# A transformer layer on eight cores: every engine's written order replaced by another, and four numbers of the planner

## The chip, the cores and the metric

One Trainium2 chip, eight cores. Each core computes one of eight sequences; nothing passes between cores. The metric is the device time in microseconds (us) of the slowest core; the median of three runs stands for a kernel.

## The reference

`x` is 8 sequences of 1024 rows of 256 numbers, float32. One layer of three parts, each on the normalised input, each added to it:

```
x = x + 0.5 * ffn(layernorm(x))
x = x + attention(layernorm(x))        # 16 heads, causal
x = x + 0.5 * ffn(layernorm(x))
```

`ffn` is `down(silu(gate(x)) * up(x))` with 768 hidden units and integer weights from -127 to 127, scaled by 1/127. In the attention q and k of a head have three numbers each; a score is `scale * q.k + (q.dir)(k.dir)`, and a value has 16 numbers. Both feed-forward parts use the same weights.

## The kernel before

Each engine runs one straight list of steps. The lists are written out by hand as strings in `ORDER` (L163): a word is a kind of step, and `*n` repeats it. `Plan.ordered` (L231) takes the next step of that kind from its queue, so that within a kind the sequence is fixed, and only the interleaving of kinds is in the string. `plan()` (L339) gives every step a cost, the steps that it waits for and the PSUM banks that it takes; from these costs `Plan.run` works out which of the eight banks each step gets. The costs have no other effect on the program: the waits between engines are semaphores that the step itself needs.

A core's 1024 rows are 8 tiles of 128. A feed-forward part or normalisation runs on tiles 0 to 3, then 4 to 7 (numbers 0 and 1) ahead of the attention; behind it come the attention's three row ranges, tiles 0 to 3, 4 and 5, 6 and 7, as feed-forward parts 2, 3 and 4. The attention has 12 units: range r and group g of four heads make unit 4r + g. The kinds that the texts name:

- TensorE: XT (transposes of the normalised input), G and U (gate and up product: four matmuls of 128x512 or 128x256, L1221), D (down product, four matmuls of 128x256, L1334), QK and V (L1221), RR (rows of q and k picked out for unit groups, L1357), MX and MXK (scores for the maxima and their causal mask, L1385 and L1253), S and SK (the same scores again, transposed, for the exponentials), PV (probabilities by values, L1431), MT, OT, TO (transposes), WO (output projection, L1442). U.2.5 is the up product of feed-forward part 2, last block (blocks count from 0); MX.11.3.3 is unit 11, bank-load 3, head 3, the last of all.
- VectorE: ST, AG, NO (statistics, their mean and variance, the normalisation), XL, HM, HA (parts of the feed-forward part), XW (a weight piece's largest value), FA and FR (flag), ID (two small identity tiles), FOLD, Q1, RW (q and k rows copied), MR (row maximum of a score bank, L1171), MB, RC and ON (reciprocal and scaling of the attention's output), RE and WR (the additions to x).
- ScalarE: HW (a weight piece to float), XC, SI (silu or tanh), HH (the high part of a product), Q0, Q2, VC, RW, EX (exponential of a score bank, L1014), MC, O, TC.
- GpSimd: RS (reciprocal square root), HL (the low part, L896), FILL, PK (the table that RR uses, L873), LOW (a small memset, when no weight is large), Q3 (third part of q and k, L902), MP.
- SyncE issues the DMAs; its list and the sizes of the loads stay as they are.

S, MX, SK and MXK are matmuls of 30 or 32 rows and run in four row groups at once; PV runs in four column groups; all others fill the array. `Plan` charges 100 ns (DRAIN) when one way of tiling follows another.

The branch: the kernel has two complete programs for TensorE, one of which treats the case of large integer weights. XW finds each piece's largest value, FA (L1046) compares them, the matmul FS (L1313) sums the comparison over the partitions, FR (L1050) takes the maximum, and TensorE reads it into a register and branches (BR). Ahead of BR, seven of the first products run but for their last matmul (`PREFIX`: four G and three U); the last matmuls run behind it. `X_LANDS` and the line with 7300.0 tell the planner when x and the weight pieces land.

Every MX takes a bank that MR must read, and every S one that EX must read, before TensorE can use it again; so TensorE, VectorE and ScalarE hold one another by the eight banks. MP.a needs the last MR of unit a; MT.a, MC.a and the S of unit a follow it.

```python
        for word in ORDER[engine].split():
            kind, _, times = word.partition("*")
            out += [next(queues[kind]) for _ in range(int(times or 1))]
```

Of the kernel before, what the change touches and what calls it, by code (L numbers as in the profile page):

```python
# [17 lines left out]
CHUNK = 512  # L18
# [19 lines left out]
PREFIX = (4, 3)  # L38
X_LANDS = (3900.0, 4900.0)
# [61 lines left out]
FETCH = {key: "LW" for key in (("x", 0), ("x", 1), *WEIGHTS, ("x", 2), ("x", 3))}  # L101
# [56 lines left out]
def columns(pieces):  # L158
# [24 lines left out]
    ),  # L183
    "scalar": (
# [6 lines left out]
    ),  # L191
    "vector": (
# [1313 lines left out]
```

## Time and profile before

| | |
|---|---|
| median of three runs | 207.78 us (207.54 to 207.94) |
| the profiled execution | 207.9 us |
| its span, slowest core (core 2) | 205.9 us (others 205.1 to 205.7) |
| TensorE matmul busy | 198.0 us, 96% |
| VectorE busy | 167.3 us, 81% |
| ScalarE busy | 138.0 us, 67% |
| GpSimd busy | 61.5 us, 30% |
| granted TensorE clock | 1.000 (the higher level), 0.999 on core 5 |

The span runs from the first to the last instruction of the slowest core; the time of the execution is 2.0 us longer. Busy time counts an instruction from its start to its end, and of two that overlap once. A matmul's end is modelled. A row of a timeline has the start in us from the span's start, the duration in us, the engine, the line, the operation, what it writes and reads, the number of instructions merged, and in brackets the idle time of the engine ahead of it and what ended it.

### The profile page before, as it was taken

The page shows a single profiled execution, that of the slowest core. Times are in us where ns is not written, and L with a number is a line of the kernel's source. Part 1 is how long each engine was busy: PE and PEld are TensorE (multiplying, and loading weights), DVE is VectorE, ACT ScalarE, POOL GpSimd, SP SyncE. Part 2 cuts the span into 40 slices and gives each one's busy share as a digit, 9 for nine tenths or more (in the row PEclk, how much of TensorE's full clock was granted, in tenths as well). Part 3 has the DMA queues.
Part 4 walks back from the last instruction along what each step waited for, and adds up shares of the span by engine and source line. Part 5 has one row for each costly group of instructions (what it writes and reads, how often), then busy time and mean ns, then how long its engine had stood idle before and what let it go on. Part 6 is the DMA issues. An engine that isn't in the chain of part 4 may idle for free.

```text
span 205.9 us, 6317 instructions; the slowest of 8 cores (205.1 to 205.9 us)
## 1 busy us (share of the span) xinstructions
PE 198.0 (96%) x2453; PEld 134.9 (66%) x2453; DVE 167.3 (81%) x397; ACT 138.0 (67%) x292; POOL 61.5 (30%) x128
## 2 busy tenths in 40 slices
PE   7897999999999999999999999999999999999993
PEld 2465898668756856446566466555566467779992
DVE  3796988358999999999999999999989881226772
ACT  2354942581258769888858979777798977872850
POOL 7503885796140411011010311001041421225400
PEclk9999999999999999999999999999999999999999
DMA  5876000000000432200000000000000000000212
GB/s 150 265 253 181 3 2 0 2 5 0 0 3 3 120 89 87 90 4 0 3 0 3 5 5 0 3 0 3 3 0 3 0 6 3 0 3 0 76 57 80
DMA packets 6342, 7.78 MB, mean 38 GB/s; under 512 B 1768, under 2 KB 3912, under 8 KB 6312
## 3 DMA queue, kind: packets, MB, share of 16 engines
q1 hardware_dynamic: 6312, 7.35, 11.6%
q8 instruction: 22, 0.36, 0.7%
q14 instruction: 8, 0.07, 0.1%
HBM read 5.10 MB, written 2.04 MB: 35 GB/s over the span
## 4 chain that ended last, share of the span: by engine, by line
PE 86%; DVE 6%; DMA 3%; issue 2%; ACT 1%; SPq 0%; DVEq 0%
PE banks L1221 26%; PE banks L1431 17%; PE banks L1385 13%; PE banks L1334 12%; PE banks L1253 5%; PE banks L1442 4%; DVE maxima L1171 4%; DMA w_f<-w_gate 3%; PE banks L1300 2%; PE banks L1408 2%; PE banks L1357 1%; PE banks L1416 1%; PE banks L1396 1%; PE banks L1399 1%; DVE x_lo L1112 1%
## 5 line engine op out<-in xcount | busy, mean ns | idle before, releaser
L1014 ACT ACTIVATE probs<-banks 128x512 f32<-128x512 f32 (+1 forms) x160 | 79.6, 566 | 15.9 <-PE banks L1253 8.3
L1171 DVE TENSOR_REDUCE maxima<-banks 128x1 f32<-128x512 f32 (+3 forms) x128 | 67.2, 578 | 2.5 <-PE banks L1253 1.3
L1221 PE MATMUL banks<-x_hi,w_hi 128*128 128x512 f32 (+1 forms) x120 | 41.5, 367 | 0.5 <-DVE x_lo L1112 0.5
L1221 PE MATMUL banks<-x_lo,w_hi 128*128 128x512 f32 (+1 forms) x120 | 39.3, 349 | 1.3 <-issue 1.3
L1431 PE MATMUL banks<-probs,v_aug 128*32 128x256 f32 (+3 forms) x576 | 38.6, 385 | 0.1
L1385 PE MATMUL banks<-k_rows,q_rows 30*128 30x512 bf16 (+3 forms) x192 | 35.5, 327 | 0.0
L896 POOL TENSOR_TENSOR h_lo<-h_sb,h_hi 128x512 fp32r<-128x512 f32 (+1 forms) x24 | 27.3, 1153 | 22.3 <-ACT h_hi L971 22.1
L1385 PE MATMUL banks<-q_rows,k_rows 30*128 30x256 bf16 (+3 forms) x288 | 33.4, 272 | 0.2
L1171 DVE TENSOR_REDUCE maxima_own<-banks 128x1 f32<-128x256 f32 (+2 forms) x64 | 27.1, 477 | 1.4 <-PE banks L1253 1.0
L1253 PE MATMUL banks<-edges,steps 32*128 32x32 bf16 (+1 forms) x704 | 27.9, 180 | 0.0
L963 ACT ACTIVATE act_sb<-banks 128x512 f32<-128x512 f32 (+1 forms) x30 | 15.1, 514 | 16.7 <-PE banks L1221 16.2
L1221 PEld LDWEIGHTS banks<-x_hi,w_hi 128*128 128x128 f32 x120 | 22.7, 189 | 5.2 <-DVE x_lo L1112 1.2
L1221 PEld LDWEIGHTS banks<-x_lo,w_hi 128*128 128x128 f32 x120 | 22.7, 189 | 4.0 <-issue 1.7
L1253 PEld LDWEIGHTS banks<-edges,steps 32*128 32x128 bf16 x704 | 22.7, 92 | 3.2 <-issue 0.5
L1334 PE MATMUL banks<-w_hi,h_hi 128*128 128x256 f32 x96 | 24.7, 293 | 0.0
L1131 DVE TENSOR_TENSOR h_sb<-act_sb,banks 128x512 f32<-128x512 f32 (+1 forms) x30 | 17.0, 575 | 8.5 <-PE banks L1221 5.2
L1334 PE MATMUL banks<-w_hi,h_lo 128*128 128x256 f32 x96 | 23.7, 282 | 0.0
L1431 PEld LDWEIGHTS banks<-probs,v_aug 128*32 128x32 f32 x576 | 14.9, 109 | 12.1 <-issue 3.2
L1385 PEld LDWEIGHTS banks<-q_rows,k_rows 30*128 30x128 bf16 x288 | 11.3, 92 | 13.0 <-ACT probs L1014 3.6
L1334 PEld LDWEIGHTS banks<-w_hi,h_hi 128*128 128x128 f32 x96 | 18.3, 190 | 1.3 <-issue 1.1
L1385 PEld LDWEIGHTS banks<-k_rows,q_rows 30*128 30x128 bf16 x192 | 11.7, 91 | 11.1 <-issue 3.6
L919 POOL CAST max_parts<-maxima_all 128x8 bf16<-128x8 f32 x8 | 1.8, 219 | 56.2 <-DVE maxima_all L1178 56.2
(98 smaller groups left out, 258.8 us busy)
## 6 DMA issues: line engine op xcount, KB each, us to landing
x<-x_in SPq DMA_DIRECT2D x4, 256.0 KB, 6.1
rows_dram<-qk_parts SPq DMA_DIRECT2D x6, 144.0 KB, 2.4
w_f<-w_gate SPq DMA_DIRECT2D x3, 256.0 KB, 6.7
w_f<-w_up SPq DMA_DIRECT2D x3, 256.0 KB, 6.9
w_f<-w_down SPq DMA_DIRECT2D x3, 256.0 KB, 7.9
out<-x SPq DMA_DIRECT2D x3, 256.0 KB, 2.6
q_rows<-rows_dram SPq DMA_DIRECT2D x4, 128.0 KB
k_rows<-rows_dram SPq DMA_DIRECT2D x4, 128.0 KB
```

Of the source, the lines that this page charges most:

```text
L896: nc.gpsimd.tensor_tensor(h_lo[:, m, 0:n], h_sb[:, m % 3, 0:n], h_hi[:, m, 0:n], ALU.subtract).then_inc(hlo_done, 1)
L963: nc.scalar.activation(act_sb[:, m % 3, 0:w], bank(("G", q, m))[:, 0:w], f, scale=s).then_inc(act_done, 1)
L1014: nc.scalar.activation(probs[:, unit % PROBS, j, 0:n], bank(("S", a, u, j))[:, 0:n], ACT.Exp).then_inc(exp_done, 1)
L1131: nc.vector.tensor_tensor(h_sb[:, m % 3, 0:w], act_sb[:, m % 3, 0:w], bank(("U", q, m))[:, 0:w], ALU.mult).then_inc(h_done, 1)
L1171: last = nc.vector.tensor_reduce(to, bank(("MX", a, u, j))[:, o:o + n], AX_X, ALU.max)
L1221: op = nc.tensor.matmul(to, stationary, moving, start=(first and k == 0), stop=(last and k == len(ops) - 1))
L1253: last = nc.tensor.matmul(blocks[:, masks[0]:masks[-1] + 1:every, cols], steps[r, int(of_s), step, :], edge, start=False, stop=(step == HP ...
L1300: last = nc.tensor.transpose(bank(("XT", l, kc, s))[:, i * P:(i + 1) * P], xn[l % 2][:, i, kc * P:(kc + 1) * P], ident[:, :])
L1334: last = nc.tensor.matmul(to, stationary, moving, start=(m == 0 and n == 0 and (i == 2 * h or q == NQ - 1)), stop=(m == MH - 1 and n == le ...
L1385: op = nc.tensor.matmul(bank(key)[:, o:o + width], stationary, moving, start=(n == 0), stop=last)
L1431: last = nc.tensor.matmul(bank(("PV", a, 0))[ROWS * j:ROWS * (j + 1), f:f + n], v_aug[:, t, g * HPG + j, :], probs[:, (E0[a] + u) % PROBS, ...
L1442: last = nc.tensor.matmul(bank(("WO", r, h, 0))[:, i * C:(i + 1) * C], o_c[:, kc, at:at + P], w_o[:, kc, :], start=(kc == 0 and i == 0), s ...
```

## The change

Four numbers of the planner change: `X_LANDS` is set to 4000 and 5700 ns, the other loads are taken to land 800 instead of 900 ns apart, the step from FR to the branch is given 850 ns of lag on FR's side, and BR's own cost falls from 1100 to 350 ns on top of the seven last matmuls. The strings of TensorE, ScalarE, VectorE and GpSimd are replaced by others of the same words in the same numbers; SyncE's stays. The instructions are the same; their interleaving on four engines and the banks that they get are others. FS comes ahead of the seventh opening product, and one ST comes between FA and FR.

```diff
@@ -36,7 +36,7 @@
 PROBS = 4
 BANKS = 8
 PREFIX = (4, 3)
-X_LANDS = (3900.0, 4900.0)
+X_LANDS = (4000.0, 5700.0)
 BY_TANH = (False, False, True, True, False)
 PIECES = 3
 WARMING = (12, 3, 4, 4)
@@ -162,44 +162,45 @@
 ORDER = {
     "tensor": (
-        "WU*2 XT*2 WU XT*2 WU G*2 U*2 G*2 U FS BR U G U XT G U D*2 XT D*6 G D*4 G U*2 G U G XT*2 G QK G U*3 "
-        "RR*2 D*2 MX*3 MXK*3 MX D*3 MX MXK MX*3 MXK*3 D*4 MX*2 MXK MX*2 MXK*3 D*3 RR V RR V MXK MX*4 MXK*4 "
-        "RR*2 XT*2 MT RR*2 S MX SK S SK S MXK MX SK MXK MX MXK MX MXK QK S MX MXK MX MXK S SK MX SK MX MXK MX "
...
-        "U MX S*2 MX U MX S*2 MX G OT S MX MT G MX S MX S PV S MX SK*2 S PV MX*3 S MXK SK MXK SK PV S MX "
-        "MXK*2 S*2 PV MX*3 MXK S MXK*2 TO G S*3 MX*2 MXK MX WO OT WO S*3 MX U G MT MX S*3 SK S SK U*2 MX*2 "
-        "S*3 SK*2 S PV*2 S*3 MX S MX PV MX*2 MXK*2 S*2 PV MX*2 S MXK*2 S U PV S*2 MX*2 MXK MX*2 MXK*2 S MXK "
-        "PV S*3 SK*4 XT*2 D*2 OT G MT D*2 S*4 PV*2 D TO S*4 U G D*3 S*4 D U PV S*4 SK*4 PV*3 G OT*2 G WO TO G "
-        "U WO U D*2 U D*2 G U XT*2 D*3 G*3 U*2 G*2 U*2 D U D G U D*6"
+        "WU*2 XT*2 WU XT*2 WU G*2 U G*2 U FS U BR U G*2 U*2 D*3 XT*2 D*4 G D*5 G*2 U*3 G XT*2 U QK G D G D U "
+        "RR*2 U MX*2 MXK*2 MX MXK MX MXK D*3 MX*3 MXK MX MXK*3 D RR D RR D*3 MX*4 MXK*4 D RR D RR V MX*2 MXK "
+        "MX MXK*2 RR V MX*2 MXK MX MXK MT RR XT*2 MXK MX S SK MX MXK S SK MXK V MX*3 MXK MX S MXK MX SK MX "
...
+        "MX*2 MXK S MXK S PV*2 MX*2 S*2 MXK MX*2 S MXK*3 G OT U MX MXK S*3 G S MX*3 PV S*2 SK*2 S MX PV S "
+        "SK*2 MX*2 MT WO TO S*2 MX*2 PV MX*2 MXK*2 S*2 PV MX*2 MXK S*2 MXK WO OT MX*2 MXK S MXK S PV MX MXK "
+        "MX S MXK S*3 U S*3 SK S SK*3 PV MT D TO S*4 PV*2 S*4 D*2 XT D XT D*2 S*4 D G D*2 S*4 SK*4 PV*4 OT U "
+        "OT G D U TO WO*2 G U G D G*2 U*2 D*2 U XT*2 D*3 G*2 U*2 G D U G*2 U G U*2 D*7"
     ),
     "scalar": (
-        "LA XC HW XC*3 HW*5 SI HW SI*2 HH SI HH HW HH HW HH SI XC SI XC HH*2 SI*3 HH*2 XC*2 SI Q0 SI Q2 SI "
-        "HH*3 RW HH VC RW VC RW XC*2 MC RW EX*7 Q0 EX Q2 VC EX MC VC EX*10 O EX MC EX*10 O EX*4 MC EX*7 O EX "
...
-        "TC EX*5 SI EX MC SI EX*7 O EX TC EX SI EX HH EX*3 HH EX*2 MC SI EX*6 HH EX*8 O EX*4 HH EX XC*2 EX*3 "
-        "MC EX*2 SI EX O EX TC HH EX SI EX*11 O HH SI*2 HH*2 TC SI HH SI HH XC*2 TB HH*2 SI*3 HH SI HH SI "
-        "HH*2 SI HH*2"
+        "LA XC*2 HW XC*2 HW*5 SI*3 HH*2 HW SI HH SI*2 HH HW XC*2 HH*2 HW SI*2 HH XC*2 HH SI*2 Q0 Q2 HH SI*2 "
+        "HH RW HH*2 RW*2 VC*2 MC RW XC*2 EX*2 VC EX Q0 EX Q2 EX*2 MC VC EX*12 O EX*2 MC EX*10 MC EX*3 O EX*8 "
...
+        "TC EX*4 HH EX*2 XC EX O XC EX*7 SI EX*2 O TC HH SI*4 HH SI HH*2 XC*2 TB SI HH SI HH SI HH*2 SI*3 "
+        "HH*4"
     ),
     "vector": (
-        "WM ST*2 AG ST*2 NO AG NO XW NO*2 XL XW XL*3 XW*7 FA FR ST*2 AG ST*2 NO AG NO HM NO*2 HM*3 ID HM XL "
-        "HM XL FOLD RE*2 ST*3 AG ST HM AG NO HM NO*3 HM Q1 HM*2 RW HM MR*9 RE*2 ST*3 AG MR ST MR AG NO RW "
-        "NO*2 MR NO MR*4 RW*2 MR*10 Q1 MR*23 RC MR ON MR*10 RC MR*2 ON MR MB MR*8 RC MR ON MB MR*9 RC MR*2 ON "
...
-        "HA WR RC MR HM ST ON ST MR HA HM*2 AG MR*6 NO MR*2 HM NO MR*4 MB XL*2 RC ON HA HM HA HM RC ON RC HA "
-        "ON HA HM HA WR ST*2 AG HM NO*2 HA XL*2 HM*2 RE*2 HM*3 HL*3 HM*2 RE HL HM HL*2 RE*2"
+        "WM ST*2 AG ST*2 NO AG NO XW NO*2 XL*2 XW XL*2 XW*7 FA ST FR ST AG NO*2 ST*2 ID AG HM*2 NO HM*2 NO "
+        "HM*2 XL*2 FOLD RE ST*2 AG RE ST*2 NO AG NO HM NO*2 HM Q1 HM*3 RW HM MR*7 RW MR*5 RE*2 ST*3 AG ST MR "
+        "AG MR*2 NO*4 MR*2 RW MR*3 RW MR*8 Q1 MR*22 RC MR ON MR*11 MB MR*7 RC MR*4 RC MB ON*2 MR*8 RC MR*2 ON "
...
+        "HM MR*7 HA RC HM ON MR*2 MB MR*4 HA MR*7 WR RC MR ON MR*3 MB ST*2 HM AG NO*2 XL*2 RC*2 ON*2 HA HM HA "
+        "WR HM ST*2 AG HA*2 HM NO*2 HA HM*2 HA HM XL*2 RE HM*2 HL RE HM HL HM*2 HL*3 HM RE HL RE*2"
     ),
     "gpsimd": (
-        "TR RS*4 HL*6 FILL RS*2 PK HL LOW HL Q3 HL*4 RS*2 MP*2 Q3 MP*5 RS MP RS MP*3 HL*3 RS MP HL*6 RS HL*3"
+        "TR RS*4 HL*6 FILL RS*2 HL PK HL Q3 HL*4 LOW MP RS*2 MP Q3 MP*6 RS*2 MP*2 HL*3 MP*2 HL*2 RS HL*2 RS "
+        "HL*5"
     ),
...
 
     issued, landed = 740.0, [*X_LANDS] + [
-        7300.0 + 900.0 * n for n in range(len(FETCH) - 2)]
+        7300.0 + 800.0 * n for n in range(len(FETCH) - 2)]
...
         add("vector", ("XW", *key), 600, after=loaded)
     add("vector", ("FA",), 120, after=[("XW", *key) for key in WEIGHTS])
     add("tensor", ("FS",), 60, after=[("FA",)], banks=1)
-    add("vector", ("FR",), 120, after=[("FS",)], frees=[(("FS",), None)])
-    add("tensor", ("BR",), 1100 + 0.25 * sum(PREFIX) * (1.68 * CHUNK + 58), after=[("FR",)] +
+    add("vector", ("FR",), 120, after=[("FS",)], frees=[(("FS",), None)], lag=850.0)
+    add("tensor", ("BR",), 350 + 0.25 * sum(PREFIX) * (1.68 * CHUNK + 58), after=[("FR",)] +
         [(kind, 0, m) for kind, n in zip("GU", PREFIX) for m in range(n)])
```

## Rows read from the trace of the kernel before

**Rows 1.** The page's chain that ended last, by engine
```profile
PE 86%; DVE 6%; DMA 3%; issue 2%; ACT 1%; SPq 0%; DVEq 0%
```

**Rows 2.** Stretches: length, busy us (count) of each engine, clock, DMA share, GB/s
```profile
47.25:168.07 120.82, 120.42 (x1866) 73.86 (x1865) 116.45 (x270) 91.51 (x191) 22.10 (x60) 1.00 0.06 18
168.07:202.30 34.23, 34.23 (x364) 29.91 (x361) 16.08 (x46) 22.49 (x57) 9.93 (x15) 1.00 0.07 25
```

**Rows 3.** Waits from 46 to 168 us: us in total, times, longest
```profile
PEld banks L1385 <- DVE maxima L1171: 6.3, 15, 0.8
...
PEld banks L1385 <- ACT probs L1014: 5.8, 15, 0.8
```

**Rows 4.** Timeline at the branch; the last row is core 6
```profile
15.46 0.17 DVE L1046 TENSOR_SCALAR above<-int_max 128x9 f32<-128x9 f32 x1
...
16.34 0.20 PE L1313 MATMUL banks<-above,ones 128*1 128x9 f32 x2
...
16.57 0.15 DVE L1050 TENSOR_REDUCE flag<-banks 1x1 int32<-1x9 f32 x1 [0.94 <-PE banks L1313]
...
17.88 1.87 PE L1221 MATMUL banks<-x_lo,w_hi 128*128 128x512 f32 x7 [1.34 <-issue]
...
16.00 0.17 DVE L1046 TENSOR_SCALAR above<-int_max 128x9 f32<-128x9 f32 x1
```

**Rows 5.** Timeline of GpSimd from 30 to 60 us
```profile
35.88 0.11 POOL L873 MEMSET pads<- 128x13 f32 x1
...
40.29 1.29 POOL L896 TENSOR_TENSOR h_lo<-h_sb,h_hi 128x512 fp32r<-128x512 f32 x1
...
43.38 1.17 POOL L902 TENSOR_TENSOR qk_parts<-qk_rest,qk_parts 128x512 bf16<-128x512 f32 x1
```

**Rows 6.** Timeline: ID's casts, GpSimd beside them, a NO in PK's time
```profile
22.53 3.81 POOL L896 TENSOR_TENSOR h_lo<-h_sb,h_hi 128x512 fp32r<-128x512 f32 x3 [0.17 <-ACT h_hi L971]
...
23.10 0.82 DVE L1071 CAST ident_bf<-ident 128x128 bf16<-128x128 f32 x1
...
24.02 1.14 DVE L1077 CAST ident_q<-ident 128x108 bf16<-128x108 f32 x1
...
35.84 0.78 DVE L1103 TENSOR_SCALAR xn<-x,mv,rstd 128x256 f32<-128x256 f32 x1
```

**Rows 7.** Timeline of VectorE from 154 to 170 us
```profile
154.67 0.42 DVE L1088 BATCH_NORM_STATS2 stats<-x 128x6 f32<-128x256 f32 x1
...
158.45 0.24 DVE L1095 BATCH_NORM_AGGREGATE mv<-stats 128x2 f32<-128x6 f32 x2
...
163.26 0.41 DVE L1103 TENSOR_SCALAR xn<-x,mv,rstd 128x256 f32<-128x256 f32 x1
163.58 1.28 DVE L1171 TENSOR_REDUCE maxima_own<-banks 128x1 f32<-128x512 f32 x2
164.85 0.69 DVE L1131 TENSOR_TENSOR h_sb<-act_sb,banks 128x512 f32<-128x512 f32 x1
...
169.60 0.21 DVE L1185 RECIPROCAL inverse<-banks 128x8 f32<-128x8 f32 x1 [0.30 <-PE banks L1408]
169.84 0.29 DVE L1197 TENSOR_TENSOR o_rows<-banks,inverse 128x128 f32<-128x128 f32 x1
```

**Rows 8.** Timeline of TensorE: U.2.5 between two strips, and OT.9
```profile
163.45 0.50 PE L1221 MATMUL banks<-x_hi,w_hi 128*128 128x512 f32 x1
163.79 0.39 PE L1221 MATMUL banks<-x_lo,w_hi 128*128 128x512 f32 x1
...
164.25 0.39 PE L1221 MATMUL banks<-x_lo,w_hi 128*128 128x512 f32 x1
164.57 1.07 PE L1431 MATMUL banks<-probs,v_aug 128*32 128x256 f32 x16
...
169.18 0.38 PE L1408 MATMUL banks<-ident,o_t 128*128 128x128 f32 x2
```

**Rows 9.** Timeline of ScalarE from 168 to 184 us
```profile
180.15 1.64 ACT L1014 ACTIVATE probs<-banks 128x384 f32<-128x384 f32 x4 [0.53 <-PE banks L1253]
```

28 rows, old and new, of the table ORDER are left out of this document.

## The prediction

> **What bounds the kernel now.** I read the page's busy times and its chain first, then stretches, then waits, then timelines. The chain that ended last is TensorE for 86% of the span, VectorE for 6% and waits for nothing shown 2% [rows 1]. The reader is to see that TensorE's busy share says little here: row-tiled and column-tiled matmuls of the attention are booked as busy while they wait for one another. Stretches tell more. From VectorE's first row maximum (47.25 us) to its last (168.07 us) VectorE works 116.45 of 120.82 us, so it idles 4.37 us only; from there to TensorE's last matmul TensorE works 34.23 of 34.23 us, VectorE 16.08 [rows 2]. So there are three stages: a head of 47.25 us; a middle that VectorE sets, because every score tile must pass its maximum; and a tail that TensorE sets. In the middle TensorE is the one that is held: its weight loads for scores wait 6.3 us for maxima that have not yet emptied a bank and 5.8 us for exponentials [rows 3]. A matmul that the change moves inside the middle is therefore worth nothing by itself; what counts is how much VectorE work stands ahead of the last maximum, how much TensorE work stands behind it, and when the first maximum starts.
>
> **Head, the branch.** Nothing is added or removed anywhere: the kernels issue the same instructions, and only orders and planner numbers differ. Before, TensorE runs all seven opening products and then the flag's matmul FS at 16.34, although its input was ready at 15.63; the flag's maximum FR starts at 16.57 and ends at 16.72; the first matmul behind the branch starts at 17.88, that is 1.16 us after FR [rows 4]. The change puts FS ahead of the seventh product, three matmuls of 0.23 us each [rows 8], 0.69 us. FS then starts at about 15.75 and FR at about 16.05, when one ST that the change puts ahead of it (0.42 us [rows 7]) is done. FR ends at 16.2, and the branch is passed 1.16 us later, at 17.4, the 0.69 us of matmuls long done. That is 0.5 us earlier. On core 6 the input of FS is ready only at 16.17 [rows 4], since weights landed late there; such a core gains 0.1 us at most.
>
> **Head, ID.** ID (three small VectorE operations) moves from between HM.0.3 and HM.0.4 to ahead of HM.0.0. The rows show its two casts at 0.82 and 1.14 us, 2.0 us in all, while GpSimd subtracts in the same time; NO, too, takes 0.78 us in PK's time, and 0.41 us elsewhere [rows 6, 7]. At the new place GpSimd has nothing to do. Bounds for ID there: 0.6 us (three times the 0.21 us of RC, the shortest row at hand [rows 7]) and 2.1 us. I take 0.6, because these tiles are a quarter of a maximum's and the 2.0 us came beside a busy GpSimd. The Trainium skill (SBUF — State Buffer, Who interferes with whom) states it so: a cast may hold the port pair that VectorE shares with GpSimd, and the one that comes second blocks until the first ends. At the old 2.1 us the following holds. Three ST, two AG, two NO and a wait for GpSimd's RS, some 3.2 us, follow FR at 16.2, then ID, so HM.0.0 starts at 21.5. HM, its cast on ScalarE (taken as long as an HM) and GpSimd's subtraction (3.81 us for three [rows 6]) end at 24.2. TensorE is through seven closing matmuls and five products at 17.4 + 1.6 + 4.6 = 23.6 and stands 0.6 us: the whole branch gain is lost. That is a rival below.
>
> **Head, up to the first maximum.** The first maximum needs q and k rows, these need Q3 on GpSimd, and GpSimd is a solid chain before it: PK from 35.88, HL.1.0 from 40.29, LOW and HL.1.1, Q3 from 43.38 [rows 5]. The change runs HL.1.0 ahead of PK and LOW later. LOW's 0.5 us leaves the chain, but HL.1.0 must now wait for its input, which I work out to about 36.4 us, against PK's start at 35.88. The chain ends about where it did: Q3 at 43.2 to 43.4. Behind it HM.1.5 is put behind U.1.5, now the last product ahead of MX.0: it ends near 47.2, and MR.0.0.0 follows. So the 0.5 us of the branch mostly vanish in front of Q3. I take -0.2 us for the start of the first maximum, between -0.5 (all of the branch) and +0.6 (ID at its old price, and its delay handed on through the subtractions on GpSimd).
>
> **Middle.** Work of VectorE ahead of the last maximum: ST.5.0, ST.5.1, AG.5.0, NO.5.0, NO.5.1 and HM.2.5 go behind it, RC.9 and ON.9 come ahead of it; all else keeps its side. Two neighbours overlap by 0.09 us (NO's row is 0.41 and the next starts 0.32 us after it), so by rows less that overlap [rows 7]: two ST 0.66, AG 0.15, two NO 0.64, HM 0.60, in all 2.05; against it RC 0.21 and ON 0.29, which stood alone, 0.50. Net -1.55 us. VectorE's idle time I leave at 4.37 us [rows 2]. For a fall: the TensorE order gives VectorE's units less of a head start and the waits for banks should shrink. For a rise: the same fact, when TensorE comes late. Bounds: -2.2 (half gone) and +2.0 (worked out below).
>
> **Tail.** Behind MX.11.3.3 TensorE gets U.2.5 (four matmuls, 0.92 us; 1.12 with the turn into full mode and out of it) and four S strips that run together, about 0.2 us; OT.9 (two transposes, 0.3 us at most) goes ahead, and there is one stretch less. From U.2.5 a turn costs 0.1 us: its first matmul and its last take 0.34 and 0.32 us from start to start, the two between them 0.46 [rows 8]. Sum +0.7 us (0.92 + 0.2 - 0.3 - 0.1). The D.2 products, XT.5 and G.3.0 slide further back, but stay in the tail on either side, and they fill it as before. ScalarE gets the two XC.5 and EX.10.3.3 between MC.11 and EX.11.3.3 and loses SI.3.1, so two operations more, at most 0.41 us each by an EX, as XC.5 is shorter; it idled 0.53 us just ahead of EX.11.3.0 [rows 9]. That covers it but for 0.3 us, which I leave out; without the cover it would be 0.8 us.
>
> **Sum.** -0.2 - 1.55 + 0 + 0.7 = -1.05 us. The profiled execution took 207.9 us (span 205.9, and 2.0 around it), 0.1 over the median of 207.78 us. I take the same step from the median: 206.7 us. A measurement of this kernel can tell about 0.2% (0.4 us) from no change.
>
> **Rivals.** (a) VectorE idles less. For it: the 6.3 us for which TensorE waits for maxima [rows 3] show that score tiles come too early, so banks are full of them; the change sets MX later against MR. Half of 4.37 us gone gives 207.78 - 1.05 - 2.2 = 204.5 us. Against it: those idle pieces fall where TensorE was late, not early. (b) TensorE's own sequence is the bound in the middle too, and its waits don't shrink. Then moved VectorE work is worth nothing. The order has 147 stretches of one tiling mode against 144; the row's price of a turn is 0.1 us [rows 8], so +0.3, and with the head's -0.2 it gives 207.9 us: no change. The Trainium skill (TensorEngine Tiling (Array Packing), Key Properties) says that changing the tiling mode drains TensorE; by that rule each added turn speaks against this change, as the 0.1 us do. (c) Slower: VectorE starves ahead of unit 11. The change puts G.2.5, U.2.2, U.2.3, U.2.4, OT.8 and five S strips ahead of MX.11.0.0. The four products are 3.7 us [rows 8], and OT.8, the strips and the turns about 1.1 us; VectorE gets three HM, HA.2.4 (as an HM), RC.8 and ON.8 ahead of MR.11.0.0, 2.9 us [rows 7]. It decides if TensorE then issues MX.11.0.0 after VectorE has finished its earlier work; VectorE stands for up to 4.8 - 2.9 = 1.9 us there, say 2.0,, the last maximum and all behind it move, and the time is 207.78 - 1.05 + 2.0 = 208.7 us. Against it: TensorE had waited on banks for long stretches ahead of this. (d) ID keeps its old price: the first maximum starts 0.6 us later instead of 0.2 us earlier, which gives 207.5 us. (e) The change does not do what it says: flag and landings save nothing, since the slowest core decides and its weights may be late as on core 6. The head's -0.2 falls away: 206.9 us, part of the forecast.
>
> **How the numbers follow.** Forecast with (e) 0.44, range of its own 205.9 to 207.3; (a) 0.12; (b) 0.20; (c) 0.16; (d) 0.08. Faster by over 0.2%: 0.43 + 0.12 + 0.04 of (b) + 0.03 of (d) = 0.62. Slower: 0.15 of (c) and 0.03 of (b) = 0.18. The rest, 0.20, is within it. The range leaves out the farther half of (a) and the upper edge of (c): 205.1 to 208.4 us.
>
> **What would show it.** In the profile after: FS near 15.75 and the first matmul behind the branch near 17.4; ID's casts under 0.5 us together; MR.0.0.0 at 47.0 to 47.2; VectorE busy about 114.9 us between first and last maximum and idle near 4.4; the last maximum ending near 166.3; TensorE solid from there for 34.9 us. It is wrong if VectorE's idle time in the middle moves by over 1 us, if a gap opens ahead of MR.11.0.0, or if TensorE has gaps in the tail.

## The result, and the profile after

The changed kernel takes 209.68 us (median of the runs made beside runs of the kernel before; 209.41 to 209.78), the kernel before 207.78 us (207.54 to 207.94). The ratio is 1.009, with a 95% interval of 1.0078 to 1.0102: slower by 1.9 us, where 206.7 was forecast in a range up to 208.4. The profiled execution took 209.53 us and its slowest span is 207.4 us, against 207.9 and 205.9 before. All cores moved, the fastest from 205.1 to 206.8:

```profile
core 1: 207.4 us, clock 1.000
...
core 6: 206.8 us, clock 1.000
```

The chain that ended last, by engine, is the answer to [rows 1]: POOL is new in it.

```profile
PE 83%; POOL 6%; DVE 5%; issue 3%; ACT 1%; POOLq 0%; DVEq 0%
```

The timeline at the branch, core 1, against [rows 4] (the lines stand one lower in this kernel, L1314 is L1313 of before). FS starts at 15.78 instead of 16.34, FR at 16.01 instead of 16.57, the first matmul behind the branch at 17.22 instead of 17.88:

```profile
15.46 0.17 DVE L1047 TENSOR_SCALAR above<-int_max 128x9 f32<-128x9 f32 x1
15.54 0.42 DVE L1089 BATCH_NORM_STATS2 stats<-x 128x6 f32<-128x256 f32 x1
...
15.78 0.20 PE L1314 MATMUL banks<-above,ones 128*1 128x9 f32 x2
...
16.01 0.15 DVE L1051 TENSOR_REDUCE flag<-banks 1x1 int32<-1x9 f32 x1
...
17.22 0.95 PE L1222 MATMUL banks<-x_lo,w_hi 128*128 128x512 f32 x3 [0.36 <-issue]
```

ID's casts, 0.82 and 1.14 us beside GpSimd in [rows 6], at their new place:

```profile
19.18 0.21 DVE L1072 CAST ident_bf<-ident 128x128 bf16<-128x128 f32 x1
...
19.49 0.22 DVE L1078 CAST ident_q<-ident 128x108 bf16<-128x108 f32 x1
```

GpSimd from 34 to 48 us, against [rows 5]. HL.1.0 now runs from 35.94 and PK from 37.29; a second HL follows, then Q3 at 42.95 instead of 43.38:

```profile
35.94 1.41 POOL L897 TENSOR_TENSOR h_lo<-h_sb,h_hi 128x512 fp32r<-128x512 f32 x1 [0.50 <-ACT h_hi L972]
37.29 0.10 POOL L874 MEMSET pads<- 128x13 f32 x1
...
41.70 1.29 POOL L897 TENSOR_TENSOR h_lo<-h_sb,h_hi 128x512 fp32r<-128x512 f32 x1
42.95 1.17 POOL L903 TENSOR_TENSOR qk_parts<-qk_rest,qk_parts 128x512 bf16<-128x512 f32 x1
```

The two stretches of [rows 2], cut at the first maximum, the last maximum and TensorE's last matmul (length; busy us and count of PE, PEld, DVE, ACT, POOL; clock; DMA):

```profile
47.03:167.05 120.02, 119.23 (x1823) 72.71 (x1822) 114.84 (x266) 90.74 (x189) 21.23 (x59) 1.00 0.06 18
167.05:203.50 36.45, 36.45 (x405) 31.52 (x404) 18.39 (x51) 23.51 (x59) 10.74 (x17) 1.00 0.05 20
```

VectorE works 1.61 us less in the middle (116.45 to 114.84), almost exactly the 1.55 forecast, and idles 5.18 us instead of 4.37. Its last maximum ends a microsecond earlier. But the stretch behind it grew from 34.23 to 36.45 us, not to 34.9.

The next table is made from the timelines: start of TensorE's first score matmul (MX.0.0.0), end of the last maximum, start of TensorE's last matmul, and span, all in us. The two TensorE columns are means of the six cores whose matmul records are complete, the other two are means of all eight cores. Two kernels that share their orders up to a point agree up to that point within 0.2 us, most within 0.1, so tenths can be read here. The exception is e3_from_unit8, whose core 0 fell 2.1 us behind the others ahead of its first score matmul; its row leaves that core out. A stretch is a run of one way of tiling in the order, a turn is the change from one stretch to the next, and a strip is one of the score matmuls (MX, S) that run in row groups.

| kernel | stretches | first MX | last maximum ends | last matmul | span | time |
|---|---|---|---|---|---|---|
| before | 144 | 46.66 | 168.02 | 202.16 | 205.50 | 207.78 |
| after | 147 | 46.27 | 166.75 | 203.20 | 207.06 | 209.68 |
| e1_head | 144 | 46.32 | 167.79 | 201.94 | 205.22 | 207.65 |
| e2_to_unit8 | 149 | 46.34 | 168.72 | 202.89 | 206.15 | 208.76 |
| e3_from_unit8 | 142 | 46.65 | 166.66 | 203.04 | 206.87 | 209.36 |
| v_less | 144 | | 167.99 | 202.12 | 205.39 | 207.68 |
| end_before | 147 | 46.34 | 166.75 | 202.62 | 205.82 | 208.47 |
| fewer_turns | 143 | 46.33 | 167.75 | 203.56 | 206.98 | 209.67 |
| fs_early | 144 | 45.98 | 167.35 | 201.47 | 204.82 | 207.13 |

MX.11.3.3, the last score matmul for a maximum, starts at 165.77 before and at 165.59 after (same means). That is the number the forecast lacked: the last maximum moved by 1.3 us, TensorE by 0.2.

### The profile page after: what moved, and what is told of

The parts are those of the page before. It is cut to its first block, busy times and chain, and to the rows that moved or that the text cites. A ratio compares the mean times of both kernels' runs of the same rounds, so it can differ in the third digit from the quotient of the medians.

```text
span 207.4 us, 6317 instructions; the slowest of 8 cores (206.8 to 207.4 us)
## 1 busy us (share of the span) xinstructions
PE 199.7 (96%) x2453; PEld 135.5 (65%) x2453; DVE 166.3 (80%) x397; ACT 138.0 (67%) x292; POOL 61.4 (30%) x128
## 4 chain that ended last, share of the span: by engine, by line
PE 83%; POOL 6%; DVE 5%; issue 3%; ACT 1%; POOLq 0%; DVEq 0%
PE banks L1222 23%; PE banks L1432 16%; PE banks L1386 14%; PE banks L1335 11%; PE banks L1254 6%; PE banks L1443 4%; PE banks L1409 2%; DVE maxima L1172 2%; PE banks L1301 2%; PE banks L1358 1%; PE banks L1397 1%; POOL pick L886 1%; PE banks L1417 1%; POOL h_lo L897 1%; DVE x L1152 1%
## 5 line engine op out<-in xcount | busy, mean ns | idle before, releaser
L1386 PE MATMUL banks<-k_rows,q_rows 30*128 30x512 bf16 (+3 forms) x192 | 36.0, 328 | 0.5 <-DVE maxima L1172 0.5
L897 POOL TENSOR_TENSOR h_lo<-h_sb,h_hi 128x512 fp32r<-128x512 f32 (+1 forms) x24 | 27.5, 1162 | 22.6 <-ACT h_hi L972 22.4
L1386 PE MATMUL banks<-q_rows,k_rows 30*128 30x256 bf16 (+3 forms) x288 | 34.0, 273 | 0.1
L1254 PE MATMUL banks<-edges,steps 32*128 32x64 bf16 (+1 forms) x704 | 27.4, 180 | 0.0
L1254 PEld LDWEIGHTS banks<-edges,steps 32*128 32x128 bf16 x704 | 22.2, 92 | 4.6 <-issue 1.1
L1132 DVE TENSOR_TENSOR h_sb<-act_sb,banks 128x512 f32<-128x512 f32 (+1 forms) x30 | 17.0, 574 | 6.0 <-PE banks L1222 3.1
L972 ACT CAST h_hi<-h_sb 128x512 fp32r<-128x512 f32 (+1 forms) x30 | 15.8, 537 | 7.1 <-DVE h_sb L1132 7.1
```

The source lines that it names most:

```text
L897: nc.gpsimd.tensor_tensor(h_lo[:, m, 0:n], h_sb[:, m % 3, 0:n], h_hi[:, m, 0:n], ALU.subtract).then_inc(hlo_done, 1)
L972: nc.scalar.copy(h_hi[:, m, 0:w], h_sb[:, m % 3, 0:w]).then_inc(hhi_done, 1)
L1132: nc.vector.tensor_tensor(h_sb[:, m % 3, 0:w], act_sb[:, m % 3, 0:w], bank(("U", q, m))[:, 0:w], ALU.mult).then_inc(h_done, 1)
L1254: last = nc.tensor.matmul(blocks[:, masks[0]:masks[-1] + 1:every, cols], steps[r, int(of_s), step, :], edge, start=False, stop=(step == HP ...
L1386: op = nc.tensor.matmul(bank(key)[:, o:o + width], stationary, moving, start=(n == 0), stop=last)
```

## Experiments

Theory A: TensorE's own sequence is the bound nearly everywhere, and the changed order gives it more turns, unevenly spread strips and new waits; VectorE's 1.6 us were slack. Rival B, the prediction's own picture: VectorE sets the middle, and the loss lies where it is starved. Theory C, beside either: the outputs at the end are issued later and get in each other's way.

**Where the loss sits.** Three kernels join the two sets of strings at a point: every step that stands ahead of the cut keeps the one kernel's order on all engines, the rest follows in the other's.

```diff
 e1_head, tensor (kernel after up to MX.0.1, then before)
-"... U FS BR U G U XT G U D*2 XT D*6 ... RR*2 D*2 MX*3 MXK*3 MX D*3 ..."
+"... FS U BR U G*2 U*2 D*3 XT*2 D*4 ... RR*2 U MX*2 MXK*2 MX MXK MX MXK ..."
 e2_to_unit8: after up to PV.5.0 on TensorE and MR.8.0.0 on VectorE, then before
 e3_from_unit8: before up to PV.4.2 on TensorE and ST.4.2 on VectorE, then after
```

> The changed kernel up to its first score matmul for a maximum, the kernel before behind it. Theory A (TensorE's own sequence is the bound everywhere; the head brings what its first score matmul gains, 46.66 to 46.27 us on the mean of the cores): 0.2 to 0.4 us under the kernel before, 207.4 to 207.6. Rival B (the head's gain is lost in front of VectorE's first maximum, which starts at 47.0 instead of 47.25): 207.6 to 207.8, not to be told from no change. If the loss sits in the head after all, over 208.

> The changed kernel up to unit 8's first score matmul, the kernel before behind it. Theory A (TensorE has gained 0.5 us of waits by the start of PV.4 and loses it, with 0.5 of structure, behind it): 207.3, so 0.3 to 0.6 under the kernel before. Rival B (VectorE sets the middle): what VectorE gained by the first maximum of unit 8 counts, and that one starts 1.0 us later in the changed kernel (114.8 against 113.8): 208.3 to 208.8.

> The kernel before up to unit 8's first score matmul, the changed kernel behind it. Theory A: the whole loss is here, 209.8 to 210.3. Rival B (loss ahead of unit 8): 207.2 to 208.2. If gains and losses add, this run's step and that of the other half sum to +1.9 us.

Measured: e1_head 207.65 us, ratio 0.9998 (0.9969 to 1.0026); e2_to_unit8 208.76, 1.0051 (1.0023 to 1.0078); e3_from_unit8 209.36, 1.0077 (1.0051 to 1.0104). In the traces a gain of the head is there and is carried to the end (last matmul -0.22, span -0.28), but the timing can't tell it from nothing. Each half of the changed order alone loses: 1.0 and 1.6 us. Theory A put the whole loss behind unit 8 and is wrong on that: e2 fell into the rival's window, which was read from the first maximum of unit 8, and e3 into neither. The two don't add to 1.9. A cut makes a seam of its own, which may be why: e2 has 149 stretches, more than either kernel.

The starts show where e2's loss enters (means, against the kernel before). At MX.8.0.0 TensorE is 0.34 us late, but VectorE is already 1.0 us late at MR.8.0.1; at MX.8.3.3 TensorE is 0.73 us late too, and it stays so to the last matmul. Between MR.0.0.0 and MR.8.0.0 VectorE idles 2.5 us in e2 and 2.6 in the changed kernel, where it idles 1.5 before. So ahead of unit 8 the new order leaves VectorE short of work by about 1 us, and the reading is that TensorE pays for it in unit 8.

The planner's four numbers are no likely cause. Worked out with the planner, they alone give only two of the 466 steps that take banks another predecessor there, both among the opening products, and e1_head has them and loses nothing. No run changes them alone.

**Which engine is the bound.** Four kernels add some work to one engine of the kernel before, two take some away: v_less leaves out half the columns of six VectorE steps, t_less half the matmuls of four products, so both compute something else. No order is touched.

```diff
 v_early, v_late (vector loop; v_late: MR.9.1.0, MR.10.0.0, MR.10.2.0)
+    if (kind, *k) in (('MR', 3, 0, 0), ('MR', 4, 1, 0), ('MR', 5, 1, 0)):
+        nc.vector.tensor_reduce(int_max[:, 0:1], x[:, 0:2, :]..., AX_X, ALU.max)
 t_early (OT)
-    for i in range(cols_of(4 + a // NG) // P):
+    for i in [*range(cols_of(4 + a // NG) // P)] * (2 if a in (0, 1, 2, 3) else 1):
 t_late (G, U)
+    for _ in range(2 if key in (('G', 2, 0), ('G', 2, 1), ('G', 2, 2), ('G', 2, 3)) else 0):
+        multiply(bank(key)..., products(kind, q, m, exact)[:1], True, True)
 v_less (HA and HM)
-    w = cols_of(norm_of(q))
+    w = cols_of(norm_of(q)) // (2 if q == 2 and m < 3 else 1)
 t_less (G.2.0 to G.2.3)
+    ops = ops[:2]
```

> The kernel before with three maxima of 128x512 added on VectorE (into a tile nobody reads any more), ahead of MR.3.0.0, MR.4.1.0 and MR.5.1.0; some 0.6 us each, 1.8 us in all. If VectorE sets the middle up to unit 8: +1.5 to +1.8 us, 209.3 to 209.6. If TensorE's own sequence does: 0 to +0.3, 207.7 to 208.1.

> The same three maxima on VectorE ahead of MR.9.1.0, MR.10.0.0 and MR.10.2.0 (1.8 us in all). If VectorE sets the middle to its last maximum, as the prediction had it: +1.5 to +1.8 us, 209.3 to 209.6. If TensorE's own sequence is the bound from unit 8 on: 0 to +0.3, 207.7 to 208.1.

> The kernel before with every transpose of OT.0 to OT.3 issued twice: 16 more on TensorE between 80 and 102 us, some 1.6 to 1.9 us in all. If VectorE sets the middle there, the waits for banks swallow it: 0 to +0.4, 207.7 to 208.2. If TensorE is the bound: +1.6 to +1.9, 209.4 to 209.7.

> The kernel before with two more 128x512 matmuls at the start of G.2.0 to G.2.3 (their result is overwritten): eight of 0.23 us between 127 and 142 us, 1.8 us in all. If VectorE sets the middle to its last maximum: 0 to +0.5, 207.8 to 208.3. If TensorE's own sequence is the bound from unit 8 on: +1.6 to +1.9, 209.4 to 209.7.

> The kernel before, in which HA.2.0 to HA.2.2 and HM.2.0 to HM.2.2 work on 256 of their 512 columns (the other half of these hidden units is left as it was, so the third feed-forward part is wrong in those columns). It takes some six times 0.27 us = 1.6 us of VectorE work out of the stretch from 130 to 155 us, about what the change took out of it (1.61), and nothing of TensorE's. The prediction's step (VectorE's work ahead of its last maximum counts in full): -1.6 us, 206.1 to 206.3. If TensorE's own sequence is the bound from unit 8 on: 0 to -0.4, 207.3 to 207.8.

> The kernel before, in which G.2.0 to G.2.3 leave out two of their four matmuls (the terms of the second half of the inner dimension), eight of 0.23 us, 1.84 us between 127 and 142 us. If TensorE's own sequence is the bound: -1.2 to -1.8 us, 205.9 to 206.5. If VectorE sets the middle: 0 to -0.4, 207.3 to 207.8. If both are close to the bound, between: taking from one alone then brings little, adding to either costs nearly all.

| kernel | work added | time | ratio (95%) |
|---|---|---|---|
| v_early | VectorE +1.8 us, 74 to 93 us | 209.15 | 1.0081 (1.0048 to 1.0114) |
| v_late | VectorE +1.8 us, 129 to 146 us | 208.43 | 1.0026 (1.0003 to 1.0048) |
| t_early | TensorE +1.7 us, 80 to 102 us | 209.37 | 1.0072 (1.0050 to 1.0093) |
| t_late | TensorE +1.84 us, 127 to 142 us | 209.81 | 1.0094 (1.0069 to 1.0119) |
| v_less | VectorE -1.1 us, 130 to 155 us | 207.68 | 1.0000 (0.9988 to 1.0011) |
| t_less | TensorE -1.84 us, 127 to 142 us | 206.94 | 0.9965 (0.9951 to 0.9980) |

The added maxima took 0.68 us each (v_late, its group by line: ns min/median/max, first and last start):

```profile
L1035 DVE TENSOR_REDUCE int_max<-x x3: 675/681/689, 129.2 to 146.1; 128x1 f32<-128x512 f32 x3
```

Three of them less the 0.09 us by which neighbours overlap are 1.8 us. TensorE's added work costs all of itself in either place (1.6 of 1.7 us and 2.1 of 1.84). VectorE's costs 1.4 of 1.8 us early and 0.7 of 1.8 late. All four additions missed the windows of their expectations, VectorE's two by falling between them. Taken away, VectorE's work brings nothing. One window of 127 to 158 us, the kernel before (core 2) above, v_less (core 0) below:

```profile
127.00:158.00 31.00, 31.00 (x421) 18.70 (x413) 29.55 (x59) 24.85 (x53) 4.48 (x11) 1.00 0.01 2
```

```profile
127.00:158.00 31.00, 31.00 (x419) 18.68 (x411) 28.44 (x58) 24.74 (x53) 4.44 (x11) 1.00 0.01 2
```

VectorE is busy 1.11 us less (not the 1.6 of the expectation), and nothing else changes: MR.10.0.0 starts at 137.85 instead of 137.88, the last maximum ends at 167.99 instead of 168.02. All the freed time is idle. VectorE's work behind unit 8, taken away alone, is worth 0.0 ± 0.25 us. t_less shows the other side: of 1.84 us taken from TensorE 0.8 come back. What holds the other 1.0 us is not shown. VectorE is the candidate: its idle time between its first and its last maximum falls from 4.33 to 3.88 us (means). So behind unit 8 TensorE is the bound, and VectorE stands close behind: v_late's last matmul comes 0.76 us later for 1.8 us of work, so about 1.0 us was slack. Ahead of unit 8 added work counts on both engines, which fits e2's loss; what taking work away there would bring was not tried.

**The price of a turn.**

```diff
 four_turns, tensor
-"... PV.10.2 PV.10.3 D.2.2.0 TO.2.0 ... PV.11.1 PV.11.2 PV.11.3 ... U.3.3 D.2.4.1 ..."
+"... PV.10.2 D.2.2.0 PV.10.3 TO.2.0 ... PV.11.1 D.2.4.1 PV.11.2 PV.11.3 ... U.3.3 ..."
```

> The kernel before with D.2.2.0 put between PV.10.2 and PV.10.3, and D.2.4.1 between PV.11.1 and PV.11.2: the same matmuls, four changes of the way of tiling more (148 stretches), in the part where TensorE has no waits. At the 0.1 us a turn of the prediction: +0.4 us, 208.1 to 208.3. If a turn hides behind other work: 207.7 to 207.9. If moving D.2.2.0 makes a bank late: up to 208.8; the trace tells that from the turns.

Measured: 208.99 us, 1.0057 (1.0040 to 1.0074), 1.2 us over the kernel before and so above the 0.4 us of the turns. TensorE's timeline, the kernel before (core 2) and then four_turns (core 0); from PV.10.2's start to TO.2.0's the same matmuls run:

```profile
171.67 1.72 PE L1431 MATMUL banks<-probs,v_aug 128*32 128x256 f32 x32
173.32 0.38 PE L1334 MATMUL banks<-w_hi,h_hi 128*128 128x256 f32 x1
...
173.90 0.38 PE L1416 MATMUL banks<-ident,o_rows 128*128 128x128 f32 x2
```

```profile
171.57 1.07 PE L1431 MATMUL banks<-probs,v_aug 128*32 128x256 f32 x16
172.57 0.39 PE L1334 MATMUL banks<-w_hi,h_hi 128*128 128x256 f32 x1
...
173.24 0.86 PE L1431 MATMUL banks<-probs,v_aug 128*32 128x256 f32 x16
174.03 0.44 PE L1416 MATMUL banks<-ident,o_rows 128*128 128x128 f32 x2
```

2.23 us become 2.46: 0.12 us for each of the two turns. At PV.11 the mean of the cores from PV.11.1 to G.3.2 grows from 2.61 to 3.33 us with D.2.4.1's 0.48 in it, the same 0.12 a turn. The other 0.8 us came with the moved steps: the strips S.11.1 last 0.69 instead of 0.34 us, and where D.2.4.1 was taken out from between U.3.3 and D.2.5.0 nothing came earlier, OT.11 to G.4.0 taking 9.24 instead of 9.28 us although 0.48 us of work had gone. So the turn is priced right, and what a moved step covered or delayed can cost more than its turns.

**The end.**

```diff
 e4_early_out, tensor and vector (kernel after)
-"... G.4.4 U.4.3 G.4.5 U.4.4 U.4.5 D.3.5.0 D.4.0.0 ..."
+"... G.4.4 U.4.3 U.4.4 D.3.5.0 G.4.5 U.4.5 D.4.0.0 ..."
-"... RE.2.0.0 HM.4.0 HM.4.1 HL.4.0 RE.2.1.0 ... HL.4.4 HM.4.5 RE.3.0.0 HL.4.5 ..."
+"... RE.2.0.0 RE.2.1.0 HM.4.0 ... HM.4.3 RE.3.0.0 HM.4.4 HL.4.2 HM.4.5 HL.4.3 ..."
 end_before: after up to G.4.1 on TensorE, TB on ScalarE and NO.6.0 on VectorE,
 then the end of before on all three (GpSimd's order is the same)
```

> The changed kernel with four steps of the end put earlier as the kernel before has them: TensorE runs D.3.5.0 ahead of G.4.5 and U.4.5 (and behind U.4.4), VectorE runs RE.2.1.0 ahead of HM.4.0, RE.3.0.0 ahead of HM.4.4, and HM.4.5 ahead of HL.4.3. The outputs of ranges 0 and 1 are then issued 2 to 3 us earlier. Theory C (the last outputs share queues with a late 256 KB output, which costs 0.3 to 0.6 us behind TensorE's end): 209.1 to 209.4 against 209.68. If the output's place costs nothing: 209.6 to 209.8. If VectorE then holds TensorE: up to 210.

> The changed kernel up to G.4.1 on TensorE, and from there the end of the kernel before on TensorE, ScalarE and VectorE. TensorE's last matmul should stay where it is in the changed kernel (203.3 us from the span's start), and the outputs of ranges 0 and 1 are issued some 2 to 3 us earlier. If the late outputs cost what the changed kernel has more behind TensorE's end (0.5 us): 209.1 to 209.3 against 209.68. If they cost nothing: 209.6 to 209.8.

Measured: e4_early_out 209.85 us, 1.0102 (1.0068 to 1.0135), no gain; end_before 208.47, 1.0040 (1.0025 to 1.0056), 1.2 us under the changed kernel. The end alone makes 1.2 of the 1.9 us, far more than was expected of it: the expectation was that TensorE's last matmul would stay where it is, and it comes 0.58 us earlier. The traces show two parts.

First, the outputs. VectorE's last instruction ends at 202.99 before, 203.96 after, 204.43 in e4, 203.43 in end_before (means), and from there to the span's end it takes 2.51, 3.10, 2.73 and 2.39 us. The DMA issues (KB each, median us from issue to landing), after and then end_before:

```profile
out<-x SPq DMA_DIRECT2D x2, 128.0 KB, 2.5
```

```profile
out<-x SPq DMA_DIRECT2D x2, 128.0 KB, 1.9
```

In the changed kernel range 1's 256 KB are issued at 202.3, right behind RE.3.0.0, and have landed at 204.4 (core 1), while the two last outputs of 128 KB are issued at 203.9 and 204.3. In the kernel before they have landed at 201.6, a microsecond before the last two are issued (202.7 and 203.1, core 2). On the mean of the cores range 1 is issued at 199.5 in before, 199.9 in end_before, 200.3 in e4 and 202.1 after, and but for the first two the end grows with it: 0.6 to 0.7 us from either of these to the last. Why, is not shown. That the outputs meet is the reading, and it can't be all of it: in e4 range 1 has landed 1.7 us before the last two are issued, and the end is still 0.2 to 0.3 us longer than in before and end_before. e4 brings part of the gain (3.10 to 2.73), but loses it on TensorE: U.4.5, then HM.4.5 and HL.4.5 come 0.4 to 0.5 us later, and D.4.5.0 waits for HL.4.5 (its start goes from 202.84 to 203.31).

Second, VectorE comes late to XL.6. VectorE's timeline of the changed kernel, core 1 (L1104 is NO, L1132 HM, L1113 XL), and GpSimd's beside it (L897 is HL):

```profile
189.47 1.74 DVE L1104 TENSOR_SCALAR xn<-x,mv,rstd 128x256 f32<-128x256 f32 x2
...
191.46 0.74 DVE L1132 TENSOR_TENSOR h_sb<-act_sb,banks 128x256 f32<-128x256 f32 x2
...
192.62 0.42 DVE L1132 TENSOR_TENSOR h_sb<-act_sb,banks 128x256 f32<-128x256 f32 x1
192.96 0.75 DVE L1113 TENSOR_TENSOR x_lo<-banks,x_hi 128x256 fp32r<-128x256 f32 x2
```

```profile
189.56 1.49 POOL L897 TENSOR_TENSOR h_lo<-h_sb,h_hi 128x256 fp32r<-128x256 f32 x2
192.39 0.74 POOL L897 TENSOR_TENSOR h_lo<-h_sb,h_hi 128x256 fp32r<-128x256 f32 x1 [1.33 <-ACT h_hi L972]
```

The same two NO in the kernel before, where GpSimd has nothing to do then, and in end_before (core 1), where two other steps stand between them:

```profile
190.06 0.74 DVE L1103 TENSOR_SCALAR xn<-x,mv,rstd 128x256 f32<-128x256 f32 x2 [0.73 <-POOL rstd L831]
```

```profile
189.54 0.99 DVE L1104 TENSOR_SCALAR xn<-x,mv,rstd 128x256 f32<-128x256 f32 x1
...
191.11 0.40 DVE L1104 TENSOR_SCALAR xn<-x,mv,rstd 128x256 f32<-128x256 f32 x1
...
192.38 0.76 DVE L1113 TENSOR_TENSOR x_lo<-banks,x_hi 128x256 fp32r<-128x256 f32 x2 [0.54 <-ACT x_hi L955]
193.05 0.74 DVE L1132 TENSOR_TENSOR h_sb<-act_sb,banks 128x256 f32<-128x256 f32 x2
```

Two NO take 1.74 us beside HL.3.1 and HL.3.2 and 0.74 alone: 1.0 us of VectorE, in a place where XL.6.1.0 and with it G.4.0 wait for it. But end_before gives back only 0.4 of that, for its NO.6.0 still stands beside HL.3.1 (0.99) and only NO.6.1 runs alone (0.40). It also runs two HM, 0.33 us each from start to start, behind XL.6 instead of ahead of it. XL.6.0.0 so starts at 192.06 instead of 192.68 (means), and 0.54 us of idle are left ahead of it. No run tells the share of the slow NO from that of the two HM. TensorE's row there, after and then end_before, from the transposes of XT.6 to G.4.0's first matmul:

```profile
191.59 0.77 PE L1301 MATMUL banks<-ident,xn 128*128 128x128 f32 x4
...
193.18 0.39 PE L1335 MATMUL banks<-w_hi,h_hi 128*128 128x256 f32 x1
...
193.85 0.36 PE L1222 MATMUL banks<-x_hi,w_hi 128*128 128x256 f32 x1
```

```profile
191.55 0.60 PE L1301 MATMUL banks<-ident,xn 128*128 128x128 f32 x4
...
193.43 0.28 PE L1222 MATMUL banks<-x_hi,w_hi 128*128 128x256 f32 x1
```

On the mean G.4.0 starts at 193.66 after and at 193.14 in end_before, and the last matmul follows by 0.58. No single gap of TensorE is over 0.2 us, and the view of waits lists none there; only the starts of two kernels side by side show them. The Trainium skill (SBUF — State Buffer, Who interferes with whom) says that VectorE in its two-port modes and GpSimd contend for one port pair, and that the one that issues first has it while the other blocks. That they hinder each other agrees with the 1.74 us against 0.74, and with ID. Who blocks does not read off the starts: NO.6.0 began at 189.47, 0.09 us ahead of HL.3.1, and is the one that took longer, while HL.3.1 and HL.3.2 took 1.49 us together and HL.3.3 alone 0.74.

**What is left, and two that went wrong.** end_before's last matmul still comes 0.46 us later than that of before, although its first score matmul comes 0.32 earlier.

```diff
 fewer_turns, tensor (end_before): WO.0.1.0 ahead of MX.7.0.1, G.2.5 ahead of MX.10.3.3
-"... TO.0.1 MX.7.0.1 MX.7.0.2 WO.0.1.0 ... U.2.4 MX.10.3.3 MXK.10.3.3 S.9.2.0 S.9.2.1 S.9.2.2 G.2.5 ..."
+"... TO.0.1 WO.0.1.0 MX.7.0.1 MX.7.0.2 ... U.2.4 G.2.5 MX.10.3.3 MXK.10.3.3 S.9.2.0 S.9.2.1 S.9.2.2 ..."
 best1, tensor (e1_head): PV.11.0 behind S.11.3 and SK.11.3
 best2: best1, and PV.10.1 behind S.10.3 and SK.10.3
```

> The changed kernel with the end of the kernel before (208.47 us, span 205.8 on the mean of the cores), in which WO.0.1.0 comes ahead of MX.7.0.1 and G.2.5 ahead of MX.10.3.3: the same matmuls in 143 stretches instead of 147. If the turns are what the changed order lacks: at 0.11 us each -0.44 us, span 205.3 to 205.5, time 207.9 to 208.1. If the strips that now come 1.0 us later starve VectorE and that counts: 208.5 to 209.2, and VectorE is idle ahead of MR.7.0.1 or MR.10.3.3.

> The new head on the kernel before (span 205.2), with PV.11.0 put behind the strips of S.11.3: one stretch less, and the exponentials of unit 11's last load start up to 1.0 us earlier, where ScalarE idled 0.53 us. If a turn costs 0.11 us and the waits behind PV.11 shrink: -0.1 to -0.4, span 204.8 to 205.1, 207.2 to 207.5. If S.11.3 has to wait for banks: span 205.2 to 205.8.

> The same, and PV.10.1 put behind the strips of S.10.3 as well: one more stretch less. If only the turn counts: 0.1 us under best1. If S.10.3 has to wait for ScalarE to empty its banks: 0.2 to 1.0 us over best1.

Measured: fewer_turns 209.67 us, 1.0103 (1.0072 to 1.0133); best1 208.21, 1.0027 (1.0014 to 1.0039); best2 208.93, 1.0060 (1.0047 to 1.0074). Each has fewer stretches than the kernel that it was made from (end_before 208.47 us, e1_head 207.65, best1), and each is slower than it. fewer_turns is slower than its expectation allowed at all. In it, 0.7 us of the loss is there at MX.8.0.0; VectorE idles 0.70 us ahead of MR.7.0.1 and 0.81 ahead of MR.11.1.0, where end_before has none and 0.43. In best1 the exponentials of S.11.3 start only 0.26 us earlier than in e1_head, not 1.0: the strips wait for banks, which PV.11.0 had covered (TensorE's timeline, core 0):

```profile
178.69 0.41 PE L1386 MATMUL banks<-q_rows,k_rows 30*128 30x256 bf16 x6
179.44 0.28 PE L1386 MATMUL banks<-q_rows,k_rows 30*128 30x256 bf16 x1 [0.34 <-DVE h_sb L1132]
```

So the remaining 0.46 us can't be settled by these. What was worked out from the orders (three turns at 0.12 us, and strips somewhat less evenly spread over the four row groups) is of that size, but no run isolates it.

**The flag alone.**

```diff
 fs_early, tensor (kernel before)
-"WU*2 XT*2 WU XT*2 WU G*2 U*2 G*2 U FS BR U G U ..."
+"WU*2 XT*2 WU XT*2 WU G*2 U*2 G*2 FS U BR U G U ..."
```

> The kernel before with one exchange on TensorE: FS ahead of the seventh opening product. If the head's gain (0.35 us at the first score matmul, 0.28 in the span with the whole new head) comes from the flag: first matmul behind the branch at 17.2 instead of 17.9 us, span 205.2 to 205.3, 207.4 to 207.6. If GpSimd's chain or ID eats it: span 205.4 to 205.6, 207.6 to 207.8.

Measured: 207.13 us, 0.9973 (0.9964 to 0.9982), 0.6 us faster than the kernel before, better than its expectation, and the fastest kernel that leaves nothing out. FS and the first matmul behind the branch (core 2):

```profile
15.76 0.20 PE L1313 MATMUL banks<-above,ones 128*1 128x9 f32 x2
...
17.26 0.95 PE L1221 MATMUL banks<-x_lo,w_hi 128*128 128x512 f32 x3 [0.41 <-issue]
```

Its gain of 0.68 us at the first score matmul reaches the end whole: last matmul -0.69, span -0.68. With the whole new head only 0.34 are left there. By its rows GpSimd's order is why, though no run changes that order alone. In fs_early, as in before, PK comes ahead of HL.1.0 (mean start 35.17), HL.1.0 at 39.58 and Q3 at 42.66; in the new head HL.1.0 starts at 35.96, PK at 37.31, Q3 at 42.99. HM.1.5, which the new head also puts later, starts at 46.47 instead of 45.53.

## Why the prediction was wrong

**Right.** FS (15.75 forecast, 15.78), the first matmul behind the branch (17.4, 17.22), the first maximum (47.0 to 47.2, 47.03), ID (0.6 us, here 0.5 from 19.18 to 19.7), VectorE's work in the middle (-1.55, -1.61). That the orders put +0.7 us of TensorE work behind MX.11.3.3 was not the error either: from there to XT.6 TensorE takes 25.8 us instead of 25.0 (means). The head's gain was taken as 0.2 us; e1_head's last matmul has 0.22, but that it is the same number as at the first maximum is in part luck, since the first score matmul gained 0.35.

**Wrong: the step "Sum", where -1.55 us of VectorE work stood as time.** The middle was taken as VectorE's because it was busy for 96% of it [rows 2]. v_less takes 1.1 us of such work out, between 130 and 155 us, and gains nothing. The tail was taken to start where the last maximum ends. But TensorE doesn't stand and wait for it: the step that needs all maxima of the unit, MT.11, starts 1.9 us after it before and 2.1 us after it now. Before, TensorE was 2.2 us past the start of MX.11.3.3 when the last maximum ended (168.02 - 165.77), after only 1.2 (166.75 - 165.59). The tail of 36.45 us is the forecast's 34.9, plus the head start that was lost, plus 0.5 at XT.6. The middle's gain and the tail's growth were one and the same microsecond. The sum that fits runs along TensorE to the end (means, against before): first MX -0.4, MX.11.3.3 -0.2, XT.6 +0.6, G.4.0 +1.0, last matmul +1.0, span +1.6. Behind MX.11.3.3 stand the forecast's own 0.7 to 0.8 us and the 0.5 at XT.6. Ahead of it the same 0.7 us of work had gone, and TensorE still lost 0.2 us: 0.9 us of new turns and waits ate the gain. Three turns at 0.12 would be 0.35 of that; the rest, uneven strips and waits for banks, is argued and not shown.

**Wrong: the tail's end.** "They fill it as before" left out where RE.3.0.0, RE.2.1.0 and NO.6 went. The outputs' place and VectorE's order ahead of XL.6, with the NO beside HL.3 in it, cost 1.2 us, the largest part of the loss, and no term and no rival had them. The prediction's own rule, that a NO beside GpSimd takes 0.78 instead of 0.41 us [rows 6, 7], was used for the head and not for the end.

**Rivals.** (b), TensorE's own sequence as the bound, was the right mechanism behind unit 8 and gave 207.9, since it had only the turns. (c) has the right direction, but neither the time (208.7) nor the place: ahead of MR.11.0.0 VectorE idles 0.37 us, not 2. (a) and (d) did not happen: idle rose by 0.8, ID cost 0.5. The prediction's own signs of being wrong were weak ones: idle moved by less than 1 us, the gap ahead of MR.11.0.0 is small, and TensorE shows no gap in the tail. (e) did not either: every core's first matmul behind the branch was earlier.

**Open.** What in the order ahead of unit 8 leaves VectorE short of work, and what e3 loses beyond the end. e2 and e3 lose 1.0 and 1.6 us; only the end (1.2) is taken apart, and within it the two parts are told by the traces and not by runs of their own.

## What to carry to other kernels

An engine that is 96% busy is the bound only if taking work from it moves the end; adding work tells too little, since with two engines near the bound adding to either costs (0.7 to 1.4 us of 1.8 for the one, all of it for the other), while taking from the wrong one gives nothing. Follow a change along the engine that runs to the end, and don't cut the sum at an event which that engine does not wait for. In a searched order single exchanges with a reason in the trace can pay whole (fs_early: 0.68 us), while a wholesale new order that looks right in its sums hides several small meetings, here 1.2 us in the last 18.

## What the runs showed that was not expected

But for one late core of e3_from_unit8, the same order gives the same starts within 0.2 us on a mean of six cores, run after run, so that a shift made at 16 us can be followed to 202 us unchanged. A turn of the tiling costs 0.12 us in the middle of solid work. The last two outputs land 1.9 to 2.1 us after their issue (means), or 2.4 to 2.6 us when 256 KB are issued 1.6 us ahead of them.
